# Causal attention: values as the stationary operand, so that the products come out transposed

## The edit

In the product with the values the operands change places. Before, a block of transposed exponentials (64 of its 128 query columns at a time) was stationary, the values of a head moved with 64 columns, and the result had the queries on the partitions. Now the values of a head (64 columns) are stationary, the whole block of transposed exponentials moves with 128 columns, and the result has the head dimensions on the partitions and the queries as columns, which is the layout that the output projection wants. The number of matmuls of a pair falls from 144 to 72. Four tiles share one bank, and one multiplication of 128x512 divides them. The divisor has to stand along columns there: the reciprocals of the sums are spread over 64 columns a head (N), TensorE transposes that spread tile (TZ, where the divided products were transposed before), and ScalarE copies it (KZ). Then VectorE multiplies (Z). The order of the pieces of all three engines and the banks of the pieces are new.

```diff
--- before.py
+++ after.py
@@ -275,23 +275,22 @@
 CA_LOOP_FROM, CA_LOOP_TO = 1, BATCH * PAIRS - 1
 
 
-CA_TENSOR = [("W0", 0), ("T70", -1), ("T71", -1), ("S0", 0), ("T72", -1), ("S1", 0), ("T73", -1), ("V6", -1), ("T00", 0),
-             ("S2", 0), ("S3", 0), ("T10", 0), ("V7", -1), ("T20", 0), ("V0", 0), ("S4", 0), ("TZ1", -1), ("V1", 0),
-             ("T21", 0), ("T30", 0), ("R0", 1), ("T31", 0), ("V2", 0), ("S5", 0), ("T40", 0), ("C0", 1), ("WO1", -1),
-             ("V3", 0), ("T41", 0), ("T42", 0), ("S6", 0), ("T50", 0), ("TZ0", 0), ("V4", 0), ("T51", 0), ("C1", 1),
-             ("T52", 0), ("R1", 1), ("S7", 0), ("T60", 0), ("W1", 1), ("T61", 0), ("T62", 0), ("WO0", 0), ("V5", 0), ("T63", 0)]
-
-CA_SCALAR = [("P62", -1), ("E7", -1), ("P70", -1), ("E0", 0), ("P72", -1), ("E1", 0), ("P00", 0), ("E2", 0), ("E3", 0),
-             ("P20", 0), ("KZ1", -1), ("E4", 0), ("KR0", 1), ("P30", 0), ("P40", 0), ("KC0", 1), ("E5", 0), ("P42", 0),
-             ("KZ0", 0), ("E6", 0), ("P51", 0), ("KR1", 1), ("KC1", 1), ("P60", 0)]
-
-CA_VECTOR = [("M0", 0), ("M1", 0), ("P73", -1), ("N6", -1), ("M2", 0), ("M3", 0), ("KW0", 0), ("N7", -1), ("P10", 0),
-             ("N0", 0), ("M4", 0), ("P21", 0), ("N1", 0), ("N2", 0), ("P31", 0), ("M5", 0), ("P41", 0), ("N3", 0), ("Y1", -1),
-             ("M6", 0), ("P50", 0), ("N4", 0), ("P52", 0), ("M7", 0), ("KW1", 1), ("P61", 0), ("Y0", 0), ("P63", 0),
-             ("P71", 0), ("N5", 0)]
-
-CA_BANK = {"V0": 0, "V1": 0, "V2": 0, "V3": 0, "V4": 0, "V5": 0, "V6": 0, "V7": 0, "W1": 0, "C0": 0, "R1": 0,
-           "R0": 1, "WO1": 1, "TZ1": 1, "WO0": 1, "TZ0": 1, "W0": 1, "C1": 1}
+CA_TENSOR = [("V5", -1), ("T62", -1), ("T63", -1), ("C1", 0), ("S0", 0), ("T70", -1), ("T71", -1), ("S1", 0), ("T72", -1),
+             ("T73", -1), ("S2", 0), ("V6", -1), ("T00", 0), ("S3", 0), ("TZ1", -1), ("T10", 0), ("V7", -1), ("R1", 1),
+             ("S4", 0), ("T20", 0), ("V0", 0), ("T21", 0), ("R0", 1), ("V1", 0), ("T30", 0), ("V2", 0), ("T31", 0), ("S5", 0),
+             ("C0", 1), ("T40", 0), ("T41", 0), ("WO1", -1), ("V3", 0), ("TZ0", 0), ("S6", 0), ("T42", 0), ("WO0", 0),
+             ("T50", 0), ("T51", 0), ("V4", 0), ("T52", 0), ("W1", 1), ("S7", 0), ("T60", 0), ("W0", 1), ("T61", 0)]
+
+CA_SCALAR = [("P62", -1), ("KC1", 0), ("P70", -1), ("E0", 0), ("P72", -1), ("E1", 0), ("P00", 0), ("E2", 0), ("KZ1", -1),
+             ("E3", 0), ("KR1", 1), ("P20", 0), ("E4", 0), ("KR0", 1), ("P30", 0), ("KC0", 1), ("E5", 0), ("KZ0", 0),
+             ("P40", 0), ("P42", 0), ("E6", 0), ("P51", 0), ("P60", 0), ("E7", 0)]
+
+CA_VECTOR = [("N1", -1), ("M0", 0), ("P71", -1), ("M1", 0), ("M2", 0), ("P73", -1), ("M3", 0), ("P10", 0), ("Z1", -1),
+             ("M4", 0), ("P21", 0), ("N0", 0), ("P31", 0), ("M5", 0), ("Y1", -1), ("P41", 0), ("Z0", 0), ("M6", 0), ("P50", 0),
+             ("Y0", 0), ("P52", 0), ("KW1", 1), ("M7", 0), ("KW0", 1), ("P61", 0), ("P63", 0)]
+
+CA_BANK = {"V4": 0, "V0": 0, "V1": 0, "V2": 0, "V3": 0, "V5": 0, "V6": 0, "V7": 0,
+           "C0": 1, "R1": 1, "W0": 1, "WO0": 1, "WO1": 1, "TZ1": 1, "W1": 1, "R0": 1, "TZ0": 1, "C1": 1}
 
 
 def ca_chunks():
@@ -311,12 +310,17 @@
 CA_FREE = {0: 0, 1: 0, 2: 1, 3: 2, 4: 4, 5: 5, 6: 6, 7: 7}
 
 
+def takes_bank(piece):
+
+    return piece in CA_BANK and (piece[0] != "V" or int(piece[1]) % 4 == 0)
+
+
 def ca_previous():
 
     order, last, prev = [], {}, {}
     for c in range(3):
         for piece, off in CA_TENSOR:
-            if piece in CA_BANK:
+            if takes_bank(piece):
                 b = CA_BANK[piece]
                 if b in last:
                     prev[piece] = (last[b][0], last[b][1] - c - off)
@@ -329,7 +333,7 @@
     seen, first = set(), set()
     for c in range(CA_FIRST, CA_LAST + 1):
         for piece, off in CA_TENSOR:
-            if piece in CA_BANK and 0 <= c + off < BATCH * PAIRS and CA_BANK[piece] not in seen:
+            if takes_bank(piece) and 0 <= c + off < BATCH * PAIRS and CA_BANK[piece] not in seen:
                 seen.add(CA_BANK[piece])
                 first.add((piece, c + off))
     return first
@@ -340,7 +344,7 @@
     last, before = {}, {}
     for c in range(CA_FIRST, CA_LAST + 1):
         for piece, off in CA_TENSOR:
-            if piece in CA_BANK and 0 <= c + off < BATCH * PAIRS:
+            if takes_bank(piece) and 0 <= c + off < BATCH * PAIRS:
                 before[piece, c + off] = last.get(CA_BANK[piece])
                 last[CA_BANK[piece]] = (piece, c + off)
     return before
@@ -363,13 +367,14 @@
         rowT = [m.sb(f"ca_rowT{s}", [P, SEQ]) for s in range(2)]
         colT = [m.sb(f"ca_colT{s}", [P, SEQ]) for s in range(2)]
         val = [m.sb(f"ca_val{s}", [P, TILES, 2 * vd]) for s in range(2)]
-        zn = [m.sb(f"ca_zn{s}", [P, TILES, 2 * vd]) for s in range(2)]
         wo = [m.sb(f"ca_wo{s}", [P, P]) for s in range(2)]
         prob = m.sb("ca_prob", [P, 2, 2, SEQ])
         probT = m.sb("ca_probT", [P, 2, 2 * TILES, P])
         neg_max = m.sb("ca_neg_max", [P, TILES, 2])
         den = m.sb("ca_den", [P, TILES, 2])
         rden = m.sb("ca_rden", [P, TILES, 2])
+        spread = m.sb("ca_spread", [P, 2, 4, 2, vd])
+        share = m.sb("ca_share", [P, 2, 4 * P])
         znT = m.sb("ca_znT", [P, 2, 4 * P])
         wqkv = m.sb("ca_wqkv", [P, 3, width])
         wout = m.sb("ca_wout", [P, PAIRS, P])
@@ -393,7 +398,8 @@
         operand_copied = {k: sem(f"operand_copied_{k}") for k in OPERANDS}
         scored, max_done, exp_done = sem("scored"), sem("max_done"), sem("exp_done")
         t_filled, t_copied = [sem(f"t_filled{k}") for k in range(2)], [sem(f"t_copied{k}") for k in range(2)]
-        pv_done, rden_done, zn_done = sem("pv_done"), sem("rden_done"), sem("zn_done")
+        pv_done = sem("pv_done")
+        rden_done, spread_done, share_done = ([sem(f"{x}{k}") for k in range(2)] for x in ("rden_done", "spread_done", "share_done"))
         tz_filled, znT_done = [sem(f"tz_filled{k}") for k in range(2)], [sem(f"znT_done{k}") for k in range(2)]
         o_mm, o_add = [sem(f"o_mm{k}") for k in range(2)], [sem(f"o_add{k}") for k in range(2)]
 
@@ -475,15 +481,16 @@
                     if user in OPERANDS:
                         pe.wait_ge(operand_copied[user], pair + 1)
                     elif user[0] == "V":
-                        pe.wait_ge(zn_done, pair * TILES + int(user[1]) + 1)
+                        pe.wait_ge(znT_done[int(user[1]) // 4], pair + 1)
                     elif user[0:2] == "TZ":
-                        pe.wait_ge(znT_done[int(user[2])], pair + 1)
+                        pe.wait_ge(share_done[int(user[2])], pair + 1)
                     else:
                         pe.wait_ge(o_add[int(user[2])], pair + 2)
 
                 def do(n, par, piece):
                     if piece in CA_BANK:
-                        bank_free(n, piece)
+                        if takes_bank(piece):
+                            bank_free(n, piece)
                         bank = ps[:, F_BANK + CA_BANK[piece], :]
                     if piece in OPERANDS:
                         c = int(piece[1])
@@ -530,18 +537,17 @@
                                 pe.wait_ge(t_copied[k], chunks_until(n, t, k))
                         if t % 4 == 0:
                             pe.wait_ge(operand_copied[f"W{t // 4}"], n + 1)
+                        q = slice(P * (t % 4), P * (t % 4 + 1))
                         for j in range(t + 1):
                             for h in range(2):
-                                for b in range(2):
-                                    q = slice(64 * b, 64 * (b + 1))
-                                    last = pe.matmul(bank[q, h * vd:(h + 1) * vd], probT[:, t % 2, 2 * j + h, q], val[par][:, j, h * vd:(h + 1) * vd],
-                                                     start=(j == 0 and h == 0), stop=(j == t), skip_group_check=True)
+                                last = pe.matmul(bank[h * vd:(h + 1) * vd, q], val[par][:, j, h * vd:(h + 1) * vd], probT[:, t % 2, 2 * j + h, :],
+                                                 start=(j == 0), stop=(j == t), skip_group_check=True)
                         last.then_inc(pv_done, 1)
                     elif piece[0:2] == "TZ":
                         g = int(piece[2])
-                        pe.wait_ge(zn_done, TILES * n + 4 * g + 4)
+                        pe.wait_ge(spread_done[g], n + 1)
                         for k in range(4):
-                            last = pe.transpose(bank[:, k * P:(k + 1) * P], zn[par][:, 4 * g + k, :], keep.ident[:])
+                            last = pe.transpose(bank[:, k * P:(k + 1) * P], spread[:, g, k].rearrange("p h d -> p (h d)"), keep.ident[:])
                         last.then_inc(tz_filled[g], 1)
                     else:
                         g = int(piece[2])
@@ -575,14 +581,18 @@
                         dve.tensor_copy(probT[:, t % 2, 4 * c:4 * c + len(CA_BLOCKS[g]), :],
```

(24 more changed lines are left out.)

## The computation

```python
def _L0_attn_ref(x, W_Q, W_K, W_V, W_O):
    q = jnp.einsum('ahe,bce->bach', W_Q, x)
    k = jnp.einsum('ahe,bce->bach', W_K, x)
    v = jnp.einsum('ahe,bce->bach', W_V, x)
    n = x.shape[1]
    scores = jnp.einsum('bach,baCh->bacC', k, q)
    causal = jnp.tril(jnp.ones((n, n), dtype=bool))
    masked = jnp.where(causal, scores, jnp.float32(-MASK_VAL))
    attn = jax.nn.softmax(masked / np.float32(np.sqrt(D_HEAD)), axis=-1)
    z = jnp.einsum('bacC,baCh->bach', attn, v)
    out = jnp.einsum('aeh,bach->bce', W_O, z)
    return out
```

## The kernel as it stood

| | |
|---|---|
| time, median of 3 (lowest, highest) | 5690.69 us (5685.6, 5693.45) |
| the profiled execution: its own time, its span | 5686.19 us, 5684.3 us |
| mean granted TensorE clock | 0.975 |
| PE, matmul, busy over the span | 5279.9 us (93%) |
| VectorE busy | 4252.1 us (75%) |
| ScalarE busy | 3282.0 us (58%) |
| the causal attention: first to last record | about 70 to 1280 us |

### Profiler output for the unedited kernel

The page is one execution under the profiler, slowest core; times in us unless marked ns, Lnnn a source line. Parts: engine busy times, 40 slices in busy tenths (PEclk is TensorE's granted clock), DMA queues, the critical chain, the costliest instruction groups (busy, mean ns, idle before and its releaser), DMA issues. The chain is left out here.

```text
span 5684.3 us, 170154 instructions
## 1 busy us (share of the span) xinstructions
PE 5279.9 (93%) x66624; PEld 3587.7 (63%) x66624; DVE 4252.1 (75%) x7628; ACT 3282.0 (58%) x5529; POOL 2473.8 (44%) x3168
## 2 busy tenths in 40 slices
PE   5999999995999997999899989998999899989998
PEld 3777777772222224777577757775777577756776
DVE  5555555556888884887688858885888588858885
ACT  3555555552888884665366636663666366636663
POOL 2000000005111114775477647763777377737773
PEclk9999999996999998999999999999999999999999
DMA  1000000000000001111111111111111111111111
GB/s 33 2 2 2 2 2 2 2 2 3 1 1 1 1 1 49 25 25 26 40 26 24 23 42 25 25 24 41 23 25 27 40 23 25 26 39 24 25 25 33
DMA packets 271615, 111.66 MB, mean 20 GB/s; under 512 B 147950, under 2 KB 267628, under 8 KB 269932
## 3 DMA queue, kind: packets, MB, share of 16 engines
q1 hardware_dynamic: 270828, 100.80, 7.6%
HBM read 23.02 MB, written 2.10 MB: 4 GB/s over the span
## 5 line engine op out<-in xcount | busy, mean ns | idle before, releaser
L1506 POOL TENSOR_TENSOR lo_rot<-lo_by_cos,lo_by_sin 128x512 f32<-128x512 f32 x768 | 971.3, 1275 | 257.0 <-DVE lo_by_sin L1734 229.4
L1593 PE MATMUL lo_ps<-lo_wqk,lo_xT 128*128 128x512 f32 x1536 | 811.7, 614 | 18.2 <-ACTq L1842 18.2
L1846 ACT ACTIVATE lo_square<-lo_ps 128x512 f32<-128x512 f32 x768 | 459.1, 599 | 607.6 <-PE lo_ps L1593 477.5
L1640 PE MATMUL lo_ps<-lo_wvo,lo_pxT 128*128 128x128 f32 x6144 | 771.1, 279 | 16.3 <-ACT lo_pxT L1877 7.2
L1640 PEld LDWEIGHTS lo_ps<-lo_wvo,lo_pxT 128*128 128x128 f32 x6144 | 718.1, 192 | 37.7 <-issue 18.2
L1532 POOL TENSOR_TENSOR lo_unit<-lo_rot,lo_rnorm 128x1024 f32<-128x1024 f32 x384 | 722.8, 1903 | 15.6 <-POOL lo_rnorm L1523 0.9
L1113 DVE TENSOR_REDUCE fa_row_max<-fa_ps 128x1 f32<-128x512 f32 x1024 | 648.6, 685 | 105.1 <-PE fa_ps L1042 96.3
L1732 DVE TENSOR_TENSOR lo_by_cos<-lo_ps,lo_tables 128x512 f32<-128x512 f32 x768 | 527.7, 687 | 228.7 <-ACT lo_square L1846 184.7
L1147 ACT ACTIVATE fa_prob<-fa_ps 128x1024 f32<-128x1024 f32 x512 | 509.7, 1025 | 118.1 <-PE fa_ps L1052 73.5
L1741 DVE TENSOR_REDUCE lo_sumsq<-lo_square 128x8 f32<-128x512 f32 x768 | 489.9, 679 | 65.5 <-DVE lo_by_sin L1734 45.2
L1598 PE MATMUL lo_ps<-ident,lo_unit 128*128 128x128 f32 x3072 | 464.4, 285 | 71.0 <-POOL lo_unit L1532 67.4
(11 more groups left out here) (175 smaller groups left out, 9489.4 us busy)
## 6 DMA issues: line engine op xcount, KB each, us to landing
lo_xb<-lo_rows SPq DMA_DIRECT2D x1152, 32.0 KB
lo_xb<-lo_rows SPq DMA_DIRECT2D x768, 16.0 KB
lo_wqk<-in_Wqk SPq DMA_DIRECT2D x6, 1024.0 KB, 5.0
lo_rows<-y_in SPq DMA_DIRECT2D x192, 32.0 KB, 1.7
ff_xs<-y_mid SPq DMA_DIRECT2D x48, 128.0 KB
lo_rows<-y_in SPq DMA_DIRECT2D x192, 28.0 KB, 1.8
ff_xs<-y_mid SPq DMA_DIRECT2D x48, 112.0 KB
lo_wvT<-in_WvT SPq DMA_DIRECT2D x6, 512.0 KB, 6.1
```

Of the source, the lines that this page charges most:

```text
L1506: pool.tensor_tensor(rot[:, c].rearrange("p h d -> p (h d)"), by_cos[:, c % 2], by_sin[:, c % 2], ALU.add).then_inc(rot_done[c], 1)
L1593: last = pe.matmul(bank_of(piece), xT[par][:], wqk[:, col:col + 512], start=True, stop=True)
L1640: last = pe.matmul(bank_of("O0")[:, 0:P], pxT[:, g, h, j, :], wvo[:, g, h, j, :], start=(k == 0), stop=(k == 4 * QUAD - 1))
L1846: act.activation(square[:, c % 2], bank, ACT.Square).then_inc(squared[c], 1)
```

## Timing with the edit

Change in run time: +0.21%.

The changed kernel takes 5697.12 us (median of 20, 5691.95 to 5703.46) against 5685.81 us (median of 20, 5671.68 to 5694.83) for the kernel before. The ratio is 1.0021, with a 95% interval of 1.0015 to 1.0027: slower by a little over 0.2%, 11.3 us by the medians.

A forecast was written before the change was run, and what follows sets the result against it. The prediction took TensorE to bound the causal attention, its matmuls filling 1200.2 of 1210 us. From 5690.7 us it took 17 for the records, 5 for the division wait and 2 for the order: 5667 us, range 5638 to 5694.

The forecast's parts named there:

- the cheaper records: Value product on TensorE: a key block falls from 0.233 us to 0.214 to 0.228 us, 17 us taken in all.
- The wait for the division: TensorE's value product: its wait for the division goes, 0.17 us a pair, 5 us in all.
- The new order mostly frees the schedule: Order of pieces: three of four products no longer wait for a bank; 2 us of gain allowed.
- The strongest way to the other side: TensorE, every pair: stalls of 1.2 us more, 38 us, giving 5705 us; chance of slower overall 0.14.
- the crowded bank: Shared bank that ten pieces now pass through: with the longer chain, stalls TensorE 1.2 us more a pair, 38 us.
- the longer chain from the sums to the projection: Path from sums to output projection: with the crowded bank, stalls TensorE 1.2 us more a pair, 38 us.

## Review

### Why the prediction was wrong

The prediction was 5667 us, faster by 24 us: 17 from the cheaper records of the product, 5 from a wait for the division that would go, 2 from a freer order. Measured was 5697 us against 5686 for the kernel before, slower by 11 us. So the forecast of the change was off by 35 us.

**The cheaper records: right.** Two heads with different moving operands do run at once in two column groups. A record of 128 columns costs 54.6 ns where two of 64 cost 2 times 29.1. With the product alone exchanged in the old kernel the pair fell from 37.384 to 36.866 us and the time to 5668.95 us, ratio 0.9967 (0.9954 to 0.9980). That is 16.6 us by the period, and 17 was predicted for it.

**The wait for the division: there was none.** The prediction read 0.17 us a pair, idle time of the weight loads ahead of one product, as a wait for the division. In the kernel before the same 0.17 us stands ahead of five of the other seven products, with nothing waited for (over ten pairs: us, times, longest):

```profile
PEld ca_ps L537 <- issue: 8.6, 51, 0.2
```

And the four transposes ahead of that product (V0) take 0.587 us to its start, as those ahead of two others (V7, V6) do, 0.585 and 0.586 us. So the idle time goes with the change of tile shape, and the profile had put it down to whatever came last. These 5 us were not to be had.

**"The new order mostly frees the schedule": this is the step that failed.** It was given a gain of 2 us without a row of its own. It costs 0.60 us a pair (37.467 us in the changed kernel, 36.866 with the product alone exchanged), 18 us over the 30 steady periods, and is the main cause of the missed forecast. Neither order leaves idle time between TensorE's matmul records in its steady pairs. What differs is how often TensorE changes between its three tile shapes: 128x128 (operands, transposes, projection), 64x128 (scores) and 128x64 (value product). The kernel before does so 28 times a pair, the changed one 31 times, and six of its changes lie beside operand pieces (R, C, W), where one did. The price, from one piece's start to the next's in us, mean of 26 pairs, from both kernels:

| piece | 128x128 before and behind | small tile behind | small tile before |
|---|---|---|---|
| four transposes | 0.437 | 0.530 | 0.49 |
| operand of 512 columns | 0.861 | 0.954 | 0.962 |

So a change to a smaller tile costs 0.093 us, one back 0.05 to 0.10 us. Beside that, scores cost 0.097 us when they give way to another kind of piece (their mask records take 0.209 us to the next start in place of 0.112), and 0.048 us when they follow another kind (S3: 0.962 in place of 0.914). The operand pieces R and C alone take 3.93 us a pair where they took 3.54, because the four of them touch the small tiles on five sides and no longer on one. With the operand piece R1 moved out from between a value product and scores (V7 and S4, one change fewer) the changed kernel's pair fell by 0.147 us; with two scores (S2 and S3) parted by a transpose in the kernel before (one more) it grew by 0.146 us. The 0.60 us come out of these prices piece by piece: two more changes into a small tile 0.19, one more into scores and one more out of them 0.15, two changes back that now end at an operand 0.20, together 0.53. The last 0.07 is no change of shape: the projection WO1 takes 1.053 us, where WO0 in the kernel before, with the same kinds of neighbours, took 0.987, and its second weight load starts 0.07 us late, with a semaphore instruction ahead of it. The Trainium skill, TensorEngine Tiling (Array Packing), Key Properties, says that changing the tiling mode drains TensorE. These runs fit that and give a change its price; that it is a drain which costs the time they can't show.

**The strongest way to the other side named the wrong place.** It had the crowded bank, through which ten kinds of pieces now pass, and the longer chain from the sums to the projection stall TensorE by 1.2 us in every pair, 38 us. In the steady pairs neither does: with the division's two operations cut by 0.84 us for each half pair, the period stayed at 37.467 us. But the crowded bank does cost in the first pair, where no other work fills the time of a copy, and the prediction didn't look at the start at all.

**The start is the main cause of the measured loss.** The prediction put it at nothing. All six operand pieces of the first pair pass through one bank, where they took two, mostly by turns. Five gaps of 0.68 to 0.78 us, waits for copies out of the bank, stand between them, and TensorE keeps the slow pace until 90.83 us instead of 74.05. The gaps come to 3.6 us against 0.7, and the pieces to 12.4 us against 7.7. The first scores come 7.6 us later, and the phase, the whole causal attention, is 10.5 us longer (1223.4 against 1212.9), of which the steady pairs are 2.5. With the first pair's operands in two banks by turns and nothing else altered, the phase fell to 1213.4 us and the time to the level of the kernel before, ratio 0.9999 (0.9990 to 1.0008). The slow pace is that of 1.2 GHz, by the 2.04 us of a piece that takes 1.02 later; the first clock record, at full clock, begins where it ends. In the four traces with all six pieces in one bank that is between 88.16 and 90.83 us, in the four with two banks between 72.63 and 74.99. The Trainium skill, TensorE: Matmul & The Clock Gate, Part 1, says that TensorE starts throttled and that activity releases it. The traces agree: TensorE is idle ahead of the first piece and slow from there, the slow stretch is longer with the gaps, and closing the gaps alone ended it at 73.03 us.

The ledger of the phase, in us: product -15.5 and order +18.0 over the 30 steady periods, start with the first pair +8.0, sum +10.5; the medians say +11.3. So the order takes back the product's whole gain and 2.5 us more, and the start adds the rest. Of the 35 us by which the forecast missed, the order is 20, the start 8, the wait for the division 5, and 2 are left.

Open: the prices of the changes were read from starts and from two runs that moved one piece each; the two dearer changes back to an operand and the 0.07 us at WO1 were not run apart. Where the clock rises differs by 2 to 3 us between traces with the same start, so the start is known to about 1 us from one trace each.

### What to carry to other kernels

A gain per instruction on a full engine is real, and here it came out as computed; but a change that also rewrites the order has to be costed by the order as well: count the changes of tile shape on TensorE, at about 0.15 us for each one added in two runs here, and look for rows of the same piece with other neighbours. Look at the first pass of a software pipeline by itself. A bank that is shared without cost in the steady state can make a chain of waits there, as it did here, and while the clock is slow each piece takes double.

Before an order is changed to save such a switch, ask which copy the moved piece was hiding: with one value product moved away from between two transposes, to save 0.15 us, TensorE waited 1.4 us for a copy, about 0.6 of them because VectorE's own order had been changed too.

### What the runs showed of the hardware

- Two column groups of 64 with different moving operands run at once: 54.6 ns for a record of 128 fp32 columns, half of what it costs alone (107 ns, an estimate from 1.02 - 0.594 us for 512 columns).
- A change of tile shape isn't hidden, even where TensorE waits for nothing and its matmul records leave no idle time: 0.093 us into a smaller tile, 0.05 us back for a transpose and 0.10 us for an fp32 operand. Going straight from the value product to scores in place of over an operand made the pair 0.147 us shorter.
- The view shows a granted clock of 1.00 for the start, while the matmuls run at half the pace: 2.04 us for two records of 512 columns at 70 us, 1.02 us later. The trace has no clock record before 90.83 us (74.05 us in the kernel before). Ahead of the first one the pace has to be read from the matmul records.
